# The aggregation steps of a GNN + MoE layer: TensorE reads a table of ring slots and banks, SyncE does the counting and waiting, GpSimd passes on landings four tiles later

## The chip, the cores and the metric

The kernel runs on one core of one Trainium2 chip. The metric is the device time of one execution in microseconds (us); three executions of the kernel before have a median of 1361.55 us (1360.57 to 1361.7). Below, PE is TensorE's matmul, PEld its weight load, DVE is VectorE, ACT is ScalarE, POOL is GpSimd, SP is SyncE. A "q" behind a name (PEldq, POOLq, SPq) is the sequencer of that engine: the part that runs register, semaphore and DMA-issuing instructions in program order.

## What is computed

A layer norm, a relational graph convolution plus a linear attention block, and a mixture of experts. The part that the change touches is the mean over edges in the graph convolution, for 1250 nodes, 40,000 edges sorted by destination and 8 edge types:

```python
h_rel = jnp.einsum('ni,roi->rno', x, W_rel)            # 8 x 1250 x 512
msg   = h_rel[edge_type, src]                          # one row of 512 per edge
seg   = edge_type * N + dst
agg   = segment_sum(msg, seg, num_segments=R * N)      # sum per (type, node)
cnt   = max(segment_sum(ones, seg, num_segments=R * N), 1)
out   = x @ W_self.T + sum over types (agg / cnt) + bias
...
x = x + out + attention(xn)
x = x + moe(layernorm(x))
```

The mixture of experts behind it (8 experts, top 2) needs the finished rows of `x`, so it begins after the last edge has been added.

## The kernel before, in words

**Buckets, tiles, steps.** The destination nodes form 10 groups of 128, and with 8 types there are 80 buckets (`NB`). The kernel sorts the edges by bucket on the chip. The sorted list is cut into 313 tiles of 128 edges (`EC`). A tile that holds the end of a bucket and the start of the next is worked on once for each, so there are 313 + 79 = 392 steps (`STEPS`). The early buckets are large (about 1600 edges, 12 to 13 tiles) and the last ones small (about 200 edges, one and a half tiles), so the number of steps for a tile grows from a little over 1 to about 1.6 in the course of the stage.

**The gather (POOL, L577 to L583).** For each tile POOL issues one indirect DMA that fetches 128 rows of `h_table` (1024 half-precision numbers each: a high and a low part of 512) into one of 8 slots of the ring `msg` (`RING = 8`). From the ninth tile on it first loads one number from `last_i` (the step that ends the use of the slot), waits until `agg_done` has reached it, and raises `gather_turn`; the DMA raises `gathered[slot]` by 16 when it has landed.

**The landing (SP, L459 to L465).** SP waits for the landings in the order of the tiles and raises `tiles_in` by 1 for each. It does nothing else in this stage.

**The step (PE, L896 to L925).** PE multiplies a one-hot matrix (destination within the bucket's 128 nodes, by edge) with the tile's high half and low half (two matmuls of 128 by 512 into one of two banks of `agg`) and with a column of ones (the counts); the third matmul raises `agg_done`. Which slot and which bank a step uses is only known on the chip: `step_pack` holds for every group of 14 steps (`GRP`) one number with the first bank count and 13 bits that say whether a step moves on to the next tile or to the next bucket. PE loads that number every 14 steps into a register and works out in registers, for each step, `banks` (how many banks must have been opened) and `landed` (how many tiles must have landed), waits for `bank_ready` and `tiles_in`, every fourth step for `ohd_ready`, and turns both counts into addresses:

```python
side = pe.snap(banks % 2 * 512)
at = pe.snap(landed % RING * (2 * D))
```

**The one-hots (ACT, L688 to L697).** Two activations for each step, at most 14 steps ahead of `agg_done`; they raise `ohd_ready`.

**The end of a bucket (DVE, L1305 to L1324).** When `agg_done` says that a bucket's last step is done, DVE takes the counts' reciprocal, adds the scaled bank to `x2`, clears the bank and raises `bank_ready`. Then it loads the next bucket's last step from `bucket_end`.

**Other work in the stage.** PE puts the matmuls of the attention and self weights between the steps: after each of them two steps (`steps(2)`), until step 259; the rest of the steps follow alone. What comes next is bound to the end of the stage: DVE adds `base_sb` to `x2` (L1328), then the second layer norm, the router and the experts.

**The tables.** Before the stage, DVE works out `last_i`, `bt_f` (the bucket of each step, L1245), `step_pack` (L1246 to L1250) and the numbers that the sort needs (L1251 to L1254), and then raises `steps_set`, for which ACT's L669 waits.

Of the kernel before, what the change touches and what calls it, by code (L numbers as in the profile page):

```python
# [21 lines left out]
ALU = mybir.AluOpType  # L22
# [6 lines left out]
I32 = mybir.dt.int32  # L29

P = 128


def gnn_moe_kernel(nc, x, src, dst, etype, w_self_t, w_rel_t, gnn_bias, w_q_t, w_k, w_v, w_out, b_out,
                   gate_w, gate_b, w1, b1, w2, b2, out):
    N, D = x.shape
# [8 lines left out]
    EC = EJ + (ETAIL > 0)  # L45
    NB = NT * R
    GRP = 14
    STEPS = EC + NB - 1
    RING = 8
    AHEAD = 6  # L50
    NX = w1.shape[0]
    F = w1.shape[2]
    KF = F // P
    TOPK = 2
    XT_TILES = (TOPK * N + NX * (P - 1)) // P
    EPS = 1e-5
# [25 lines left out]
    with ExitStack() as ctx:  # L82
        def sb(name, shape, dt=F32):
            return ctx.enter_context(nc.sbuf_tensor(name, shape, dt))

        def sem(name):
            return ctx.enter_context(nc.semaphore(name))
# [35 lines left out]
        step_pack = alias("step_pack", [1, STEPS // GRP], I32, spare_at + 26 * P)  # L123
# [22 lines left out]
        work = sb("work", [P, max(ONE_HOTS // 2, RING * D + GRP * P // 2 + 8)])  # L146
# [9 lines left out]
        bias_row = work[:, 0:2 * D].rearrange("p (s d) -> p s d", s=2)  # L156
        bt_f = work[0:1, 0:4 * P]
        turn_f = work[0:1, D:D + STEPS]
        rank_f = work[:, 2 * D:2 * D + 2 * EC].rearrange("p (s j) -> p s j", s=2)
        eq_h = work[:, 4 * D:4 * D + EC].bitcast(BF16).rearrange("p (s j) -> p s j", s=2)  # L160
        bt_junk = work[:, 5 * D - 2 * NB:5 * D + 6 * NB].rearrange("p (m b) -> p m b", m=8)
        zrow = work[:, 6 * D:7 * D]
        powers = work[0:1, 7 * D:7 * D + STEPS].rearrange("p (g n) -> p g n", n=GRP)
        logit_t = work[0:NX, 0:NPAD]
        sums = work[:, 0:STEPS]
# [22 lines left out]
        iota_f = sb("iota_f", [P, 4 * P + 1])  # L188
# [15 lines left out]
        rstd = sb("rstd", [P, NT])  # L204
        gate_sb = sb("gate_sb", [P, KD, NX])
        gate_hi = sb("gate_hi", [P, KD, NX], F32R)
        gate_lo = sb("gate_lo", [P, KD, NX], F32R)
        gb_row = sb("gb_row", [P, NX])
        b2_row = sb("b2_row", [P, 2, D])
# [2 lines left out]
        pick = sb("pick", [P, 2, NT, NX])  # L212
        score = sb("score", [P, NT, NX])
        order = sb("order", [P, NT, NX])
        valid = sb("valid", [P, NT, NX])
        top = sb("top", [P, 2, NT])
        best = sb("best", [P, NT])
# [74 lines left out]
        tiles_in = sem("tiles_in")  # L292
        ndst_ready = sem("ndst_ready")
        dist_ready = sem("dist_ready")
        ohd_ready = sem("ohd_ready")
        agg_done = sem("agg_done")
        bank_ready = sem("bank_ready")
        counted = sem("counted")
        inverted = sem("inverted")
        count_zeroed = sem("count_zeroed")  # L300
# [42 lines left out]
        gathered = [sem(f"gathered{n}") for n in range(RING)]  # L343
# [9 lines left out]
        at = [tiles_at]  # L353
# [70 lines left out]
        def _(sp):  # L424
# [31 lines left out]
                sp.dma_start(t_sb, t_dram.rearrange("(k p) o -> p k o", p=P)).then_inc(mix_in, 16)  # L456


            def tile_landed(k, rounds):  # L459
                sp.wait_ge(gathered[(k + 1) % RING], 16 * rounds)  # L460
                sp.sem_inc(tiles_in, 1)  # L461

            sp.wait_ge(gidx_ready, 1)
            for g in range(EC):
                tile_landed(g % RING, g // RING + 1)  # L465

            def expert_load(i, b):
                e = i * 2 + b
# [30 lines left out]
            for t in range(NT):  # L499
                n = P if t < NT - 1 else TAIL  # L500
# [6 lines left out]
        def _(pool):  # L507
            g = nc.gpsimd
# [64 lines left out]
            pool.wait_ge(gidx_ready, 1)  # L573
            for n in range(4):
                pool.wait_ge(h_stored[n], 16 * (HT // 4))
            for t in range(EC):
                if t >= RING:  # L577
                    last = pool.value_load(last_i[0:1, t - RING:t - RING + 1], min_val=1, max_val=STEPS)
                    pool.wait_ge(agg_done, last)
                    pool.sem_inc(gather_turn, 1)  # L580
                slot = (t + 1) % RING
                g.indirect_dma_start(msg[:, slot, :], None, h_table,  # L582
                                     bass.IndirectOffsetOnAxis(ap=gidx[:, t:t + 1], axis=0)).then_inc(gathered[slot], 16)  # L583


            def split(i, b):
# [16 lines left out]
            for t in range(NT):  # L603
                n = P if t < NT - 1 else TAIL
# [11 lines left out]
            for t in range(NT):  # L616
                n = P if t < NT - 1 else TAIL
# [10 lines left out]
        def _(act):  # L628
# [70 lines left out]
            act.wait_ge(ndst_ready, 1)  # L699
            one_hots(AHEAD)  # L700
            n = 0
# [98 lines left out]
        def _(pe):  # L800
# [90 lines left out]
            last.then_inc(tile_src_done, 1)  # L891


            at_step = [0, None, None, None]

            def steps(n):  # L896

                for t in range(at_step[0], min(at_step[0] + n, STEPS)):
                    i = t % GRP
                    if i == 0:  # L900
                        packed = pe.value_load(step_pack[0:1, t // GRP:t // GRP + 1], min_val=0, max_val=P * ((1 << GRP) - 2) + NB - 1)
                        banks = pe.snap(packed % P + 1)
                        landed = pe.snap((t + 2 - banks) & (4 * P - 1))
                        at_step[1] = packed
                    else:
                        turn = pe.snap(at_step[1] % (2 * P << i))
                        banks = pe.snap(at_step[2] + (turn >= P << i))
                        landed = pe.snap(at_step[3] + (turn < P << i))
                    at_step[2:4] = banks, landed
                    if i == 0:  # L910
                        pe.wait_ge(tiles_in, landed)
                        pe.wait_ge(bank_ready, banks)
                    else:
                        pe.wait_ge(bank_ready, banks)
                        pe.wait_ge(tiles_in, landed)
                    side = pe.snap(banks % 2 * 512)
                    at = pe.snap(landed % RING * (2 * D))
                    if t % 4 == 0:
                        pe.wait_ge(ohd_ready, min(t + 4, STEPS))
                    hot = oh_dst[:, i, :]  # L920
                    mm(agg_flat[:, bass.ds(side, D)], hot, msg_flat[:, bass.ds(at, D)], start=False, stop=False, skip_group_check=True)  # L921
                    mm(agg_flat[:, bass.ds(side, D)], hot, msg_flat[:, bass.ds(at + D, D)], start=False, stop=True, skip_group_check=True)  # L922
                    mm(count_flat[:, bass.ds(side, 1)], hot, ones_h[:], start=False, stop=True, skip_group_check=True  # L923
                       ).then_inc(agg_done, 1)
                at_step[0] += n  # L925

            pe.wait_ge(gidx_ready, 1)
            n = 0
# [171 lines left out]
        def _(dve):  # L1100
            v = nc.vector
            steps = [0]

            def link(ins):

                steps[0] += 1
                ins.then_inc(dve_step, 1)
                dve.wait_ge(dve_step, steps[0])
# [138 lines left out]
            turn = turn_f.rearrange("p (g n) -> p g n", n=GRP)  # L1247
            link(v.tensor_tensor(turn[:, :, 1:GRP], turn[:, :, 1:GRP], powers[:, :, 1:GRP], ALU.mult))
            link(v.tensor_reduce(group_bits[:], turn[:, :, 1:GRP], AX_X, ALU.add))
            v.tensor_tensor(step_pack[:], group_bits[:], bt_f[:, 0:STEPS].rearrange("p (g n) -> p g n", n=GRP)[:, :, 0], ALU.add)  # L1250
            link(v.tensor_scalar(tile_col[:], bt_col[:], float(NB - 1), -1.0, ALU.min, ALU.mult))  # L1251
            link(v.tensor_tensor(tile_col[:], tile_col[:], tilecol[:], ALU.add))
            for m in range(4):
# [53 lines left out]
            for b in range(NB):  # L1307
                t, r = divmod(b, R)
                side = (b + 1) % 2
# [120 lines left out]
            for t in range(NT):  # L1430
                for c in range(TOPK):
                    q = (t * TOPK + c) % BACK
                    n = P if t < NT - 1 else TAIL
# [35 lines left out]
```

## Time and profile before

| | us |
|---|---|
| median of three runs (lowest, highest) | 1361.55 (1360.57, 1361.7) |
| the profiled execution: device time | 1360.97 |
| the profiled execution: span from first to last instruction | 1359.1 |
| first gather starts | 453.89 |
| last gather (the 313th) starts | 865.16 |
| DVE starts to add `base_sb`: the stage is over | 878.65 |

The times in the rows below are from the start of the span. The stage in question takes 425 us of it. Shares of the whole span (PE 79%, DVE 48%, ACT 44%, POOL 49%) say little here, because the stage has two stretches that are limited by different engines; the rows are by stretch. "Idle before" or square brackets name what ended an engine's wait; "issue" means that the engine waited for nothing that the profile shows, which includes the work of its own sequencer.

### The profile page before, as it was taken

The page shows a single profiled execution, that of the slowest core. Times are in us where ns is not written, and L with a number is a line of the kernel's source. Part 1 is how long each engine was busy: PE and PEld are TensorE (multiplying, and loading weights), DVE is VectorE, ACT ScalarE, POOL GpSimd, SP SyncE. Part 2 cuts the span into 40 slices and gives each one's busy share as a digit, 9 for nine tenths or more (in the row PEclk, how much of TensorE's full clock was granted, in tenths as well). Part 3 has the DMA queues.
Part 4 walks back from the last instruction along what each step waited for, and adds up shares of the span by engine and source line. Part 5 has one row for each costly group of instructions (what it writes and reads, how often), then busy time and mean ns, then how long its engine had stood idle before and what let it go on. Part 6 is the DMA issues. An engine that isn't in the chain of part 4 may idle for free.

```text
span 1359.1 us, 20822 instructions
## 1 busy us (share of the span) xinstructions
PE 1074.2 (79%) x4964; PEld 725.5 (53%) x4965; DVE 650.7 (48%) x1394; ACT 603.3 (44%) x1406; POOL 663.2 (49%) x462
## 2 busy tenths in 40 slices
PE   0799999849999687889998666550699998999980
PEld 0677777626666333344444222230478776877860
DVE  6709999997777210012234444664133332333324
ACT  7534443318888566677777877320011111111110
POOL 6095333300000477777776666255537099267006
PEclk9999999969999799999999998865799998999995
DMA  6038332200000877777776666422624374443107
GB/s 229 31 142 292 109 124 86 86 15 16 16 10 15 293 211 211 210 211 211 211 211 188 194 181 180 148 90 102 234 89 144 112 280 156 130 164 122 39 24 226
DMA packets 75408, 195.15 MB, mean 144 GB/s; under 512 B 9756, under 2 KB 10140, under 8 KB 75328
## 3 DMA queue, kind: packets, MB, share of 16 engines
q0 software_dynamic: 29984, 99.39, 24.6%
q1 hardware_dynamic: 37568, 80.60, 16.7%
q10 hardware_dynamic: 7776, 14.16, 3.0%
q8 instruction: 41, 0.67, 0.2%
q14 instruction: 39, 0.32, 0.1%
HBM read 151.31 MB, written 42.81 MB: 143 GB/s over the span
## 4 chain that ended last, share of the span: by engine, by line
PE 46%; DVE 16%; issue 12%; DMA 10%; ACT 7%; POOL 5%; POOLq 2%; DVEq 1%; SPq 0%
DMA work<-h_table,gidx 7%; DVE work L1217 5%; PE bank L805 5%; PE pair L921 5%; PE pair L805 4%; PE bank L807 4%; PE pair L807 4%; PE pair L806 4%; PE bank L806 4%; ACT work L669 4%; PE pair L922 3%; PE bank L850 3%; DVE slot_f L1224 3%; PE bank L851 2%; PE bank L1064 2%
## 5 line engine op out<-in xcount | busy, mean ns | idle before, releaser
L582 POOL DMA_INDIRECT work<-h_table,gidx x313 | 296.5, 947 | 295.5 <-DVE gidx L1300 179.8
L921 PE MATMUL pair<-work 128*128 x392 | 156.3, 399 | 90.4 <-SPq L461 41.6
L693 ACT ACTIVATE dist<-iota_f,ndst 128x128 f32<-128x128 f32 x392 | 153.6, 392 | 33.3 <-PE pair L923 23.8
L695 ACT ACTIVATE work<-dist,ones 128x128 f16<-128x128 f32 x392 | 157.4, 402 | 12.7
L922 PE MATMUL pair<-work 128*128 x392 | 154.4, 394 | 0.0
L776 ACT ACTIVATE hT_hi<-bank 128x512 fp32r<-128x512 f32 x54 | 32.4, 600 | 273.7 <-PE bank L1064 273.7
L1311 DVE TENSOR_SCALAR count_f<-pair,w_scale 128x1 f32<-128x1 f32 x80 | 17.4, 218 | 269.1 <-PE pair L923 269.0
L595 POOL TENSOR_TENSOR weights<-w_raw,weights 128x4096 fp32r<-128x4096 f32 x16 | 144.0, 8997 | 1.3
L921 PEld LDWEIGHTS pair<-work 128*128 128x128 f16 x392 | 37.9, 97 | 195.7 <-issue 193.2
L669 ACT ACTIVATE work<-iota_h,typ_i 128x394 f16<-128x394 f16 x209 | 111.1, 612 | 41.5 <-PE bank L851 23.6
L592 POOL TENSOR_SCALAR weights<-w_raw 128x4096 fp32r<-128x4096 f32 x16 | 58.3, 3645 | 143.8 <-DMA w_raw<-in_w 111.8
L850 PE MATMUL bank<-work 128*128 128x394 f16 x313 | 105.9, 338 | 25.1 <-ACT work L669 25.1
L555 POOL TENSOR_SCALAR wrel_raw<-wrel_raw,w_scale 128x2048 f32<-128x2048 f32 x8 | 44.2, 5526 | 147.6 <-DVE w_scale L1143 97.8
L851 PE MATMUL bank<-work 128*128 128x394 f16 x313 | 104.5, 334 | 0.0
L805 PE MATMUL pair<-wrel_hi,xnT_hi 128*128 128x512 f32 x216 | 96.2, 446 | 8.7 <-POOL wrel_lo L559 8.7
L805 PE MATMUL bank<-weights,hT_hi 128*128 x216 | 92.5, 428 | 6.9 <-POOL weights L595 4.3
L805 PE MATMUL pair<-weights,xT_hi 128*128 x216 | 88.6, 410 | 4.5 <-POOL weights L595 2.8
L807 PE MATMUL pair<-wrel_lo,xnT_hi 128*128 128x512 f32 x216 | 86.7, 402 | 0.0
L806 PE MATMUL pair<-wrel_hi,xnT_lo 128*128 128x512 f32 x216 | 86.2, 399 | 0.0
L807 PE MATMUL pair<-weights,xT_hi 128*128 x216 | 85.9, 398 | 0.0
L807 PE MATMUL bank<-weights,hT_hi 128*128 x216 | 85.9, 398 | 0.0
L806 PE MATMUL pair<-weights,xT_lo 128*128 x216 | 85.8, 397 | 0.0
(265 smaller groups left out, 2241.4 us busy)
## 6 DMA issues: line engine op xcount, KB each, us to landing
w_raw<-in_w SPq DMA_DIRECT2D x16, 2048.0 KB, 11.2
h_table<-stage SPq DMA_DIRECT2D x80, 256.0 KB, 2.0
wrel_raw<-in_w_rel_t SPq DMA_DIRECT2D x8, 1024.0 KB, 7.2
x_slots<-work POOLq DMA_DIRECT2D x1, 6912.0 KB, 27.8
xs<-x_slots ACTq DMA_DIRECT2D x27, 256.0 KB, 2.7
y_slots<-y_sb ACTq DMA_DIRECT2D x27, 256.0 KB, 2.0
work<-h_table,gidx POOLq DMA_INDIRECT x313, 3.7
b_row<-in_b SPq DMA_DIRECT2D x8, 512.0 KB, 4.8
```

What stands on the lines that cost most here:

```text
L582: g.indirect_dma_start(msg[:, slot, :], None, h_table, bass.IndirectOffsetOnAxis(ap=gidx[:, t:t + 1], axis=0)).then_inc(gathered[slot], 16)
L595: g.tensor_tensor(lo[:, 4 * b], raw[:], hi[:, 4 * b].bitcast(F32), ALU.subtract).then_inc(ready, 1)
L669: s.activation(oh_step[:, j % SORT, :], iota_h[:], ACT.Sign, scale=-1.0, bias=step_f[:, j:j + 1]).then_inc(step_fn_ready, 1)
L693: s.activation(dist[:, t % 2, :], iota_f[:, 1:P + 1], ACT.Square, bias=ndst[:, t:t + 1]).then_inc(dist_ready, 1)
L695: s.activation(oh_dst[:, t % GRP, :], dist[:, t % 2, :], ACT.Relu, scale=-1.0, bias=ones[:, 0:1]).then_inc(ohd_ready, 1)
L805: mm(psum, l_hi, w_hi, start=start, stop=False)
L806: mm(psum, l_lo, w_hi, start=False, stop=False)
L807: return mm(psum, l_hi, w_lo, start=False, stop=stop)
L850: mm(bank[5][:, 0:STEPS_IN], row_src[batch % 2][:, :, c], step, start=(j == 0), stop=(j == EC - 1), skip_group_check=True)
L851: mm(bank[6][:, 0:STEPS_IN], row_code[batch % 2][:, :, c], step, start=(j == 0), stop=(j == EC - 1), skip_group_check=True).then_inc(oh_us ...
L921: mm(agg_flat[:, bass.ds(side, D)], hot, msg_flat[:, bass.ds(at, D)], start=False, stop=False, skip_group_check=True)
L922: mm(agg_flat[:, bass.ds(side, D)], hot, msg_flat[:, bass.ds(at + D, D)], start=False, stop=True, skip_group_check=True)
```

## The change

- DVE makes a table `step_at` of 392 pairs of whole numbers: the place of the step's tile in the ring (slot times 1024) and of its bank (0 or 512). These are four more instructions ahead of `steps_set`, and `step_pack` stays.
- PE loads 28 numbers of that table into 28 registers every 14 steps, and for each step waits for one semaphore, `step_ready`, against a constant. Its arithmetic on counts and its waits for `tiles_in`, `bank_ready` and `ohd_ready` are gone.
- SP takes over the counts: for each step it works out `banks` and `landed` from `step_pack` as PE did, waits for `ohd_ready` (every fourth step), `bank_ready` and `tiles_in`, and raises `step_ready`.
- The landings that SP passed on are now passed on by POOL: ahead of gather t it waits for the landing of tile t - 4 (`LAG = 4`) and raises `tiles_in`; the last four landings follow after the last gather.

SP, with the new constant:

```diff
+    LAG = 4
...
-            def tile_landed(k, rounds):
-                sp.wait_ge(gathered[(k + 1) % RING], 16 * rounds)
-                sp.sem_inc(tiles_in, 1)
-
             sp.wait_ge(gidx_ready, 1)
-            for g in range(EC):
-                tile_landed(g % RING, g // RING + 1)
+            for t in range(STEPS):
+                i = t % GRP
+                if i == 0:
+                    packed = sp.value_load(step_pack[0:1, t // GRP:t // GRP + 1], min_val=0, max_val=P * ((1 << GRP) - 2) + NB - 1)
+                    banks = sp.snap(packed % P + 1)
+                    landed = sp.snap((t + 2 - banks) & (4 * P - 1))
+                else:
+                    turn = sp.snap(packed % (2 * P << i))
+                    banks = sp.snap(banks + (turn >= P << i))
+                    landed = sp.snap(landed + (turn < P << i))
+                if t % 4 == 0:
+                    sp.wait_ge(ohd_ready, min(t + 4, STEPS))
+                if i == 0:
+                    sp.wait_ge(tiles_in, landed)
+                    sp.wait_ge(bank_ready, banks)
+                else:
+                    sp.wait_ge(bank_ready, banks)
+                    sp.wait_ge(tiles_in, landed)
+                sp.sem_inc(step_ready, 1)
```

POOL:

```diff
+            def tile_landed(t):
+                pool.wait_ge(gathered[(t + 1) % RING], 16 * (t // RING + 1))
+                pool.sem_inc(tiles_in, 1)
+
             for t in range(EC):
+                if t >= LAG:
+                    tile_landed(t - LAG)
                 if t >= RING:
                     last = pool.value_load(last_i[0:1, t - RING:t - RING + 1], min_val=1, max_val=STEPS)
                     pool.wait_ge(agg_done, last)
...
+            for t in range(EC - LAG, EC):
+                tile_landed(t)
```

PE, in the loop over the steps:

```diff
                     i = t % GRP
                     if i == 0:
-                        packed = pe.value_load(step_pack[0:1, t // GRP:t // GRP + 1], min_val=0, max_val=P * ((1 << GRP) - 2) + NB - 1)
...
-                    if i == 0:
-                        pe.wait_ge(tiles_in, landed)
-                        pe.wait_ge(bank_ready, banks)
-                    else:
-                        pe.wait_ge(bank_ready, banks)
-                        pe.wait_ge(tiles_in, landed)
-                    side = pe.snap(banks % 2 * 512)
-                    at = pe.snap(landed % RING * (2 * D))
-                    if t % 4 == 0:
-                        pe.wait_ge(ohd_ready, min(t + 4, STEPS))
+                        pe.load(place, step_at[0:1, t:t + GRP, :].rearrange("p t c -> p (t c)"))
+                    pe.wait_ge(step_ready, t + 1)
+                    at = pe.snap(place[2 * i], min_val=0, max_val=(RING - 1) * 2 * D)
+                    side = pe.snap(place[2 * i + 1], min_val=0, max_val=512)
```

DVE, behind `step_pack`:

```diff
+            link(v.tensor_tensor(tile_of_step, iota_f[0:1, 1:STEPS + 1], bt_f[:, 0:STEPS], ALU.subtract))
+            link(v.tensor_scalar(bank_of_step, bt_f[:, 0:STEPS], 1.0, None, ALU.add))
+            v.tensor_scalar(step_at[:, :, 0], tile_of_step, RING - 1, 10, ALU.bitwise_and, ALU.logical_shift_left)
+            v.tensor_scalar(step_at[:, :, 1], bank_of_step, 1, 9, ALU.bitwise_and, ALU.logical_shift_left)
```

What stands in a row on two engines, before and after, with the semaphores that are waited for (a wait that stands alone is shown at the next instruction). First PE, one step of the kernel before, from the register work to the counts' matmul:

```order
L914 ISA
L915 ISA [waits bank_ready]
L921 ISA [waits tiles_in]
L921 ISA
L921 MATMUL pair<-work 128x512
L922 ISA
L922 MATMUL pair<-work 128x512
L923 REGISTER_ALU
L923 MATMUL pair<-ones_h,work 128x1
```

The same on PE after the change, for the first step of a group of 14, so with the load:

```order
L928 TENSOR_LOAD step_at
L930 ISA [waits step_ready]
L933 MATMUL pair<-work 128x512
L934 ISA
L934 MATMUL pair<-work 128x512
L935 REGISTER_ALU
L935 MATMUL pair<-ones_h,work 128x1
```

Four sequencer instructions ahead of the first matmul have become one, and every fourteenth step has the load of 28 registers ahead of it. Next POOL, from the first gather to the ninth in the kernel before:

```order
L582 DMA work<-h_table,gidx 128x1024 [waits h_stored2,h_stored1,h_stored3,h_stored0,gidx_ready]
L582 DMA work<-h_table,gidx 128x1024 x7
L578 TENSOR_LOAD last_i
L578 ISA x2
L582 DMA work<-h_table,gidx 128x1024 [waits agg_done]
```

And POOL after the change, again from the first gather to the ninth:

```order
L606 DMA work<-h_table,gidx 128x1024 [waits h_stored2,h_stored1,h_stored3,h_stored0,gidx_ready]
L606 DMA work<-h_table,gidx 128x1024 x3
L606 DMA work<-h_table,gidx 128x1024 [waits gathered1]
L606 DMA work<-h_table,gidx 128x1024 [waits gathered2]
L606 DMA work<-h_table,gidx 128x1024 [waits gathered3]
L606 DMA work<-h_table,gidx 128x1024 [waits gathered4]
L602 TENSOR_LOAD last_i [waits gathered5]
L602 ISA x2
L606 DMA work<-h_table,gidx 128x1024 [waits agg_done]
```

The wait for the landing four tiles back stands ahead of the load of `last_i`, so the load, its two register instructions and the wait for `agg_done` come after that landing.

## Rows read from the trace of the kernel before

**Rows 1.** Engines by stretch: us, PE, PEld, DVE, ACT, POOL busy, clock, DMA, GB/s.

```profile
466.00:700.00 234.00, 201.91 (x913) 100.18 (x910) 46.09 (x140) 164.93 (x461) 177.03 (x188) 0.99 0.73 211
```

**Rows 2.** POOL's timeline: start, us, engine, line, operation, wait; first, ninth, last gather.

```profile
453.89 1.10 POOL L582 DMA_INDIRECT work<-h_table,gidx  x1 [179.80 <-DVE gidx L1300]
...
464.07 0.95 POOL L582 DMA_INDIRECT work<-h_table,gidx  x1 [0.30 <-issue]
...
865.16 0.95 POOL L582 DMA_INDIRECT work<-h_table,gidx  x1 [1.75 <-PE pair L923]
```

**Rows 3.** PE's timeline: two steps that follow a long matmul, two in the late stretch.

```profile
467.06 0.38 PE L921 MATMUL pair<-work 128*128 x1
...
467.52 0.38 PE L921 MATMUL pair<-work 128*128 x1
...
800.97 0.39 PE L921 MATMUL pair<-work 128*128 x1 [0.33 <-issue]
...
801.88 0.39 PE L921 MATMUL pair<-work 128*128 x1 [0.30 <-DVE pair L1322]
```

**Rows 4.** PE's sequencer, lines L901 and L911: ns min/median/max, first and last start.

```profile
L901 PEldq TENSOR_LOAD <-step_pack x28: 300/305/491, 453.6 to 861.3; - x28
...
L911 PEldq MOVE  x28: 29/29/37, 454.7 to 862.1; - x28
```

**Rows 5.** Busy time 740 to 860, of PE's L921 (steps) and POOL's L582 (gathers).

```profile
740.00:860.00 120.00, 48.73 (x118) 11.34 (x118) 0.94 0.66 186
...
740.00:860.00 120.00, 79.37 (x85) 0.94 0.66 186
```

**Rows 6.** POOL's sequencer, 600 to 606 and 804 to 808: L578's load, L580's wait.

```profile
L578 POOLq TENSOR_LOAD <-last_i x6: 287/288/296, 600.1 to 605.6; - x6
...
L578 POOLq TENSOR_LOAD <-last_i x1: 288/288/288, 804.1 to 804.1; - x1
...
L580 POOLq EVENT_SEMAPHORE  x2: 17/17/17, 804.7 to 807.2; - x2
```

**Rows 7.** POOL's timeline: the gather behind the wait that ended at 807.2.

```profile
807.91 0.94 POOL L582 DMA_INDIRECT work<-h_table,gidx  x1 [1.39 <-PE pair L923]
```

**Rows 8.** Gathers from issue to landing; gathers of 453.5:458.9, 458.9:462, 466:700, 860:866, in order.

```profile
DMA to landing us min/median/max: 6.2/6.3/6.3
...
DMA to landing us min/median/max: 4.7/5.2/5.8
...
DMA to landing us min/median/max: 3.3/3.7/5.3
...
DMA to landing us min/median/max: 3.4/3.4/3.5
```

**Rows 9.** The same for four gathers each: first and last of 47 stretches from 466.40.

```profile
DMA to landing us min/median/max: 3.6/3.7/3.9
...
DMA to landing us min/median/max: 3.6/3.7/3.7
```

**Rows 10.** The instructions' DMA queue, 466 to 700: packets, MB, share of the 16 engines.

```profile
q8 instruction: 13, 0.21, 0.4%
```

**Rows 11.** Timelines: DVE ahead of the sort, ACT that waits for it, DVE later.

```profile
297.33 0.55 DVE L1246 TENSOR_TENSOR work<-work 1x391 f32<-1x391 f32 x1
...
300.88 4.22 ACT L669 ACTIVATE work<-iota_h,typ_i 128x394 f16<-128x394 f16 x8 [17.81 <-issue]
...
445.98 0.36 DVE L1288 TENSOR_SCALAR part_i<-code_i 128x392 int32<-128x392 int32 x1
```

**Rows 12.** DVE's timeline at the end of the stage: two buckets' ends, the add.

```profile
866.78 0.22 DVE L1311 TENSOR_SCALAR count_f<-pair,w_scale 128x1 f32<-128x1 f32 x1 [1.37 <-PE pair L923]
...
868.74 0.22 DVE L1311 TENSOR_SCALAR count_f<-pair,w_scale 128x1 f32<-128x1 f32 x1
...
878.65 0.67 DVE L1328 TENSOR_TENSOR x<-x,base_sb 128x512 f32<-128x512 f32 x1
```

**Rows 13.** Waits of SP's queue: us in total, times, longest.

```profile
SPq L461 <- DMA work<-h_table,gidx: 408.4, 313, 10.6
```

More of the change, by code:

```diff
@@ L158, in gnn_moe_kernel @@
         turn_f = work[0:1, D:D + STEPS]
+        tile_of_step = work[0:1, 2 * D:2 * D + STEPS].bitcast(I32)
+        bank_of_step = work[0:1, 3 * D:3 * D + STEPS].bitcast(I32)
         rank_f = work[:, 2 * D:2 * D + 2 * EC].rearrange("p (s j) -> p s j", s=2)
@@ L214, in gnn_moe_kernel @@
         order = sb("order", [P, NT, NX])
+        step_at = sb("step_at", [1, STEPS, 2], I32)
         valid = sb("valid", [P, NT, NX])
@@ L297, in gnn_moe_kernel @@
         bank_ready = sem("bank_ready")
+        step_ready = sem("step_ready")
         counted = sem("counted")
@@ L891, in _ @@
             last.then_inc(tile_src_done, 1)
-            at_step = [0, None, None, None]
+            at_step = [0]
+            place = [pe.alloc_register(f"place{n}") for n in range(2 * GRP)]
             def steps(n):
@@ L900, in steps @@
                     if i == 0:
-                        packed = pe.value_load(step_pack[0:1, t // GRP:t // GRP + 1], min_val=0, max_val=P * ((1 << GRP) - 2) + NB - 1)
-                        banks = pe.snap(packed % P + 1)
-                        landed = pe.snap((t + 2 - banks) & (4 * P - 1))
-                        at_step[1] = packed
-                    else:
[L906 to L909, printed above, removed]
-                    if i == 0:
-                        pe.wait_ge(tiles_in, landed)
-                        pe.wait_ge(bank_ready, banks)
-                    else:
-                        pe.wait_ge(bank_ready, banks)
-                        pe.wait_ge(tiles_in, landed)
-                    side = pe.snap(banks % 2 * 512)
-                    at = pe.snap(landed % RING * (2 * D))
-                    if t % 4 == 0:
-                        pe.wait_ge(ohd_ready, min(t + 4, STEPS))
+                        pe.load(place, step_at[0:1, t:t + GRP, :].rearrange("p t c -> p (t c)"))
+                    pe.wait_ge(step_ready, t + 1)
+                    at = pe.snap(place[2 * i], min_val=0, max_val=(RING - 1) * 2 * D)
+                    side = pe.snap(place[2 * i + 1], min_val=0, max_val=512)
                     hot = oh_dst[:, i, :]
```

## The prediction

> **What bounds the kernel now.** I read the stage from its two ends inwards: gathers first, then steps. From the first gather at 453.89 to the last at 865.16 [rows 2] lie 312 intervals of 1.318 us in the mean, but they are of two kinds. From 466 to 700 POOL starts 188 gathers in 234 us, one every 1.25 us, each 0.94 us of busy time [rows 1]; with a pause of 0.30 us ahead of it, as the ninth has [rows 2]. In this stretch POOL is the bound, and PE, though busy for 202 of 234 us with steps and the long matmuls between them, keeps up. From 740 on the picture turns: 85 gathers and 118 steps in 120 us [rows 5], so 1.41 us a gather and 1.02 us a step. There PE sets the pace, not with its array but with its sequencer: two steps in a row stand 0.91 us apart, while the same three matmuls take 0.46 us where the register work was done under a long matmul [rows 3]. After the last gather another 13.5 us pass until DVE adds `base_sb` [rows 2, 12], because PE has several tiles in hand.
>
> **What the change takes away.** PE's register work and its waits, so about 0.45 us of each step of the late stretch. PE then needs 118 x 0.46 = 54 of 120 us there and ceases to be the bound. What is late next is what this forecast turns on: POOL, and on POOL the new wait.
>
> **The wait on POOL.** Ahead of gather t POOL now waits for the landing of gather t - 4, and behind that wait stand, in order, the load of `last_i`, two register instructions, the wait for `agg_done` and the gather; everything that waits for tiles waits for that. Before, nothing on POOL depended on a landing. POOL starts four gathers in 4 x 1.251 = 5.0 us. The new chain for the same four is: landing, then restart. The restart is in the trace, at a place where POOL stood in its wait for `agg_done`: from the load's start at 804.1 to the wait's end at 804.7 are 0.6 us, and from a wait that ended at 807.2 to its gather at 807.91 another 0.7 [rows 6, 7]; with the new wait's own instruction I take 1.35 us (1.3 to 1.4). The landing takes 3.7 us in the median from the gather's start, 3.3 to 5.3 [rows 8]. 3.7 + 1.35 = 5.05: at the median the two are level, and every landing slower than 3.65 makes POOL late by the difference. POOL can't make that good, since 1.251 us is its fastest.
>
> So the slowest landing of each four counts. I read it for 47 stretches of 5.005 us with four gathers each, the first and the last of which are shown [rows 9]: in 34 it is 3.7 to 3.9 (mean 3.78), in 13 it is 4.1 to 5.3, mean of all 3.99. In the same 234 us one queue moved 13 packets of instructions of 16 KB each [rows 10], one for each slow four; that is a reading, and nothing in the sum hangs on it. With gathers further apart landings get a little faster (3.4 at the end, where they come slowly [rows 8]); for a pace that is 5% slower I take off 0.05. A four costs 3.99 - 0.05 + 1.35 = 5.29 us, in place of 5.0 in the early stretch and 5.6 in the late one. That is the main term: the early stretch loses, the late one wins.
>
> **The sum**, against the profiled execution (1360.97, which is 0.6 under the median of the runs):
> 1. DVE's table: four instructions on 392 numbers, right ahead of what ACT waits for at 300.88 (its idle time before is 17.81 us, so nothing covers them) [rows 11]. 0.55 us for a row of that kind in f32, 0.36 to 0.40 for whole numbers, with two waits between: +1.8 (1.3 to 2.7).
> 2. First gathers: the fifth waits for the first landing, 453.89 + 6.3 + 0.75 = 460.9; it lands some 4.9 us later (between 5.8 and 4.7 [rows 8], as the load that slows them is ending), so the ninth starts at 465.8 + 1.35 = 467.2 in place of 464.07 [rows 2].
> 3. The other 304 gathers are 76 fours: 76 x 5.29 = 402, the last starts at 869.0 in place of 865.16: +3.8 with term 2.
> 4. Tail: landing 3.4 [rows 8], two semaphores and the issue 0.3, a step 0.65, a bucket's end on DVE 1.96 [rows 12], and 0.7 for the bucket before it: 7.0 in place of 13.5: -6.5.
>
> Together -0.9, so 1360.1; moved by half of the 0.6 to the median, **1360.5 us**. Of that 0.1 us in landing or restart is worth 76 x 0.1 = 7.6 us; the case's own range is 1352 to 1369.
>
> **What I cost at nothing.** SP: the arithmetic that took PE at most 0.45 us a step is 392 x 0.45 = 176 us on an engine that waited 408 us for landings [rows 13]; it can be done ahead of the waits. One more semaphore in the way to PE (under 0.2 us) delays PE, not POOL: a slot is needed again eight gathers later, 10 us, and a landing, two steps and a bucket's end take under 7. POOL's added instruction itself (17 ns [rows 6]) is covered: its sequencer comes round every 1.10 us (605.6 - 600.1 for five) against 1.25 of the engine; uncovered it would be 313 x 17 ns = 5 us.
>
> **PE's load of 28 registers** has no row. A load of one takes 0.305 us, setting a register 29 ns [rows 4]. The low end is 0.3 us, the high end 28 x 0.305 = 8.5. I take 0.305 + 27 x 0.029 = 1.1, nearest to the row of the move, because one instruction pays the way to memory once: 28 loads, 31 us, under PE's idle time in both stretches. The Trainium skill speaks against this ("Runtime: NRT & Kernel Launch", section "Instruction fetch mechanics"): there a register load takes about 200 ns a register even in bulk, for loads from HBM. By it the load would be some 5.6 us and the sum near that of the first rival; no row here shows more than one register at a time.
>
> **Rival 1, slower: the registers come one after the other.** Place: PE, every 14 steps. For it: 0.305 us for one number is mostly a way to memory, and nothing says that 28 numbers share it. Against: it is one instruction. From 466 to 700 there are 17 loads; at 1.32 us a gather the 188 gathers take 248 us, PE's work 202, so it begins to count at 46 / 17 = 2.7 us a load. At 5.5 us, the middle of what lies above, the stretch grows by 17 x 5.5 - 46 = 48 us; the late stretch takes it (54 + 8.5 x 5.5 = 101 of 120): 1360.5 + 48 = 1409. At 8.5 us it is 99 more in the early stretch and some 14 in the late one, 1474. Chance 0.32. The Trainium skill's rule above would be this case.
>
> **Rival 2, faster: the wait is met in time.** Landings of 3.6 and a restart of 1.2 or less give under 5.0; then POOL runs at 1.251 throughout: 304 x 1.251 = 380 in place of 402, 1338.5; if only the slow landings count, about 1350. For it: the margin is 0.05 us at the median. Against: 13 of 47 fours are late by 0.4 or more whatever the restart is. Chance 0.11.
>
> **Rival 3: the step isn't shortened.** If SP passes a step on no faster than PE worked it out (0.91 us), the late stretch stays as it is, and the early one loses 188 x 0.07 = 13, with the table 1376. Against: SP's work lies ahead of its waits. Chance 0.05.
>
> **The chances.** The forecast's case has 0.52, and it lies so near to nothing that I split it 0.17 faster, 0.21 within 0.2% (2.7 us, about what a measurement here can tell from no change), 0.14 slower. Rivals 1 and 3 are slower (0.37), rival 2 faster (0.11). Faster 0.28, same 0.21, slower 0.51: the likeliest single time lies near no change, most of the chance above it. For 8 in 10 the range goes down to 1346, which leaves out most of rival 2 (0.08), and up to 1420, which leaves out loads over some 6 us (0.11).
>
> **What would show it.** In the trace after: starts of gathers in the early stretch, in the mean 1.32 us apart and no longer even, with a longer gap behind each late landing (1.25 and even: rival 2); in the late stretch 1.32 too, not 1.41, and PE's steps about 0.46 us apart when several are ready; the load of 28 registers at about 1 us (above 2.7: rival 1, and PE without idle time from 466 to 700); the last gather near 870.8 and 7 us from there to the add of `base_sb`; ACT's L669 starting near 302.7. The forecast is wrong if POOL's idle time ends on landings nowhere, or if PE is the engine that POOL still waits for.

## The result, and the profile after

| | before | after |
|---|---|---|
| median of five (lowest to highest), us | 1360.57 (1358.7 to 1361.7) | 1368.04 (1366.97 to 1370.01) |
| ratio, 95% interval | | 1.0058 [1.0044, 1.0073] |
| profiled execution: device time, span | 1360.97, 1359.1 | 1368.04, 1366.4 |
| first, ninth, last gather start | 453.89, 464.07, 865.16 | 455.82, 468.19, 878.87 |
| DVE starts to add `base_sb` | 878.65 | 886.58 |

The change makes the kernel 0.6% slower. In the changed kernel the gather is L606, POOL's wait for a landing L596, its load of `last_i` L602, its wait for `agg_done` L604; a step's matmuls on PE are L933 to L935, PE's load of 28 registers L928, and SP raises `step_ready` in L483.

Busy time of the engines in the early stretch, columns as in [rows 1]:

```profile
466.00:700.00 234.00, 186.74 (x845) 91.11 (x843) 40.03 (x124) 153.85 (x429) 166.30 (x176) 0.99 0.69 198
```

The same from 740 to 860, of POOL's L606 alone and then of PE's L933 alone (with PEld), which answer to [rows 5]:

```profile
740.00:860.00 120.00, 81.48 (x87) 0.91 0.66 189
...
740.00:860.00 120.00, 50.87 (x123) 12.47 (x122) 0.91 0.66 189
```

The early stretch has 176 gathers in place of 188, so 1.33 us each; the late one 87 in place of 85, 1.38 each. What was lost early did not come back late. POOL's timeline (start, us, engine, line, operation, idle before and what ended it) at the ninth gather, in two places between, and at the last:

```profile
468.19 0.95 POOL L606 DMA_INDIRECT work<-h_table,gidx  x1 [0.34 <-DMA work<-h_table,gidx]
...
500.61 0.95 POOL L606 DMA_INDIRECT work<-h_table,gidx  x1 [0.68 <-PE pair L935]
501.86 0.95 POOL L606 DMA_INDIRECT work<-h_table,gidx  x1 [0.31 <-issue]
503.11 0.95 POOL L606 DMA_INDIRECT work<-h_table,gidx  x1 [0.30 <-DMA work<-h_table,gidx]
504.36 0.95 POOL L606 DMA_INDIRECT work<-h_table,gidx  x1 [0.30 <-DMA work<-h_table,gidx]
505.70 0.95 POOL L606 DMA_INDIRECT work<-h_table,gidx  x1 [0.39 <-DMA work<-h_table,gidx]
...
605.99 0.95 POOL L606 DMA_INDIRECT work<-h_table,gidx  x1 [0.30 <-DMA work<-h_table,gidx]
609.63 0.94 POOL L606 DMA_INDIRECT work<-h_table,gidx  x1 [2.70 <-issue]
...
878.87 0.95 POOL L606 DMA_INDIRECT work<-h_table,gidx  x1 [0.30 <-DMA work<-h_table,gidx]
```

Before the change, the idle time of the early stretch was 0.30 us, set by "issue", as at the ninth gather [rows 2]. Now landings set the pace. The five gathers from 500.61 show the chain that the prediction described: the gather of 500.61 landed at 504.28 (3.67 us later), and the gather four later starts 1.42 us behind that, at 505.70. What POOL's sequencer does in these 1.42 us (the wait for the landing, the load, the wait for `agg_done`; durations in ns, then first and last start):

```profile
L596 POOLq EVENT_SEMAPHORE  x1: 17/17/17, 504.3 to 504.3; - x1
...
L602 POOLq TENSOR_LOAD <-last_i x1: 297/297/297, 504.4 to 504.4; - x1
...
L604 POOLq EVENT_SEMAPHORE  x1: 17/17/17, 505.0 to 505.0; - x1
```

The gather at 609.63 is something else: 2.70 us idle, ended by "issue". The part on the pauses of POOL's sequencer comes back to it.

PE's timeline at two steps of the early stretch that were ready:

```profile
700.05 0.39 PE L933 MATMUL pair<-work 128*128 x1
...
700.52 0.38 PE L933 MATMUL pair<-work 128*128 x1
```

The loads of 28 registers on PE's sequencer, all of the stage (ns min/median/max, first and last start):

```profile
L928 PEldq TENSOR_LOAD <-step_at x28: 1871/1876/2070, 455.6 to 872.2; - x28
```

ACT's timeline where it waits for the tables:

```profile
302.49 1.65 ACT L695 ACTIVATE work<-iota_h,typ_i 128x394 f16<-128x394 f16 x3 [19.41 <-issue]
```

DVE's timeline at the end of the stage: the starts of the last two buckets' ends, and the add of `base_sb`:

```profile
882.71 0.22 DVE L1327 TENSOR_SCALAR count_f<-pair,w_scale 128x1 f32<-128x1 f32 x1
...
884.66 0.22 DVE L1327 TENSOR_SCALAR count_f<-pair,w_scale 128x1 f32<-128x1 f32 x1
...
886.58 1.87 DVE L1344 TENSOR_TENSOR x<-x,base_sb 128x512 f32<-128x512 f32 x3
```

Steps that are ready follow 0.47 us apart; the load takes 1.88 us; ACT starts 1.61 us later than in [rows 11]; and the last buckets' ends follow on DVE without a pause, 1.95 us each.

### The profile page after: what moved, and what is told of

Read it like the earlier page. It is cut to its first block, busy times and chain, and to the rows that moved or that the text cites. A ratio compares the mean times of both kernels' runs of the same rounds, so it can differ in the third digit from the quotient of the medians.

```text
span 1366.4 us, 20742 instructions
## 1 busy us (share of the span) xinstructions
PE 1063.5 (78%) x4964; PEld 720.8 (53%) x4965; DVE 652.8 (48%) x1398; ACT 597.5 (44%) x1406; POOL 663.3 (49%) x462
## 4 chain that ended last, share of the span: by engine, by line
PE 37%; DMA 20%; DVE 15%; issue 13%; ACT 6%; POOL 5%; POOLq 3%; DVEq 1%; SPq 0%
DMA work<-h_table,gidx 17%; DVE work L1229 5%; PE bank L831 5%; PE pair L831 4%; PE pair L832 4%; PE pair L833 4%; PE bank L833 4%; PE bank L832 4%; ACT work L695 4%; DVE slot_f L1236 3%; PE bank L876 2%; POOLq L602 2%; PE bank L877 2%; PE bank L1076 2%; ACT count_junk L666 2%
## 5 line engine op out<-in xcount | busy, mean ns | idle before, releaser
L606 POOL DMA_INDIRECT work<-h_table,gidx x313 | 296.5, 947 | 309.1 <-DVE gidx L1316 181.6
L933 PE MATMUL pair<-work 128*128 x392 | 156.3, 399 | 105.6 <-SPq L483 92.3
L933 PEld LDWEIGHTS pair<-work 128*128 128x128 f16 x392 | 38.8, 99 | 201.8 <-issue 189.1
```

What stands on the lines that cost most here:

```text
L606: g.indirect_dma_start(msg[:, slot, :], None, h_table, bass.IndirectOffsetOnAxis(ap=gidx[:, t:t + 1], axis=0)).then_inc(gathered[slot], 16)
```

## The experiments

**Theory A**: the loss sits on POOL. The new wait takes from POOL's sequencer its lead over its own engine; from then on every late landing and every pause of the sequencer delays all later gathers. **Theory B**: the loss sits on PE and SP (the load, the lower granted clock, 0.91 from 740 to 860 against 0.94 before, one more semaphore), so that slots come free later. Times are medians; the ratios are to the kernel before on the same chip.

**The distance of the wait: 6 and 5 in place of 4.**

```diff
-    LAG = 4
+    LAG = 6
```

> The changed kernel with LAG = 6 in place of 4, nothing else. Theory A (the wait for the landing of tile t - 4 on POOL is what is lost: it takes away POOL's sequencer's run-ahead, so that each late landing or pause of the sequencer delays all later gathers): the landing of six gathers back lies some 7.5 us back, landings take 3.7 to 5.3 plus 1.4 of restart, so hardly a gather waits; intervals in the mean 1.26 in place of 1.356, the last gather starts near 850 in place of 878.9, time 1341 (1336 to 1348). Theory B (the loss sits on PE and SP: the load of 28 registers at 1.9 us, the lower clock behind it, one more semaphore, so that slots come free later): no change, 1366 (1363 to 1370).

Measured: 1341.34 us, ratio 0.9862 [0.9845, 0.9878]. The last gather starts at 846.66, the mean interval from the ninth on is 1.258 us. POOL's waits from 466 to 846 (what ended them: us in total, times, longest) in the changed kernel:

```profile
POOL work L606 <- DMA work<-h_table,gidx: 49.9, 139, 0.9
POOL work L606 <- PE pair L935: 41.7, 80, 2.9
POOL work L606 <- issue: 22.4, 63, 2.7
```

The same with 6:

```profile
POOL work L606 <- issue: 59.7, 190, 1.5
POOL work L606 <- PE pair L935: 32.3, 106, 0.3
POOL work L606 <- DMA work<-h_table,gidx: 2.1, 7, 0.3
```

Together that is 114.0 us of idle time ahead of 282 gathers, then 94.1 ahead of 303, and landings have all but gone from the list. The entries of PE name the semaphore that came last, not always what held POOL: by the rows of its sequencer, no wait for `agg_done` held in the changed kernel (0 of the 304 gathers from the tenth on; 103 before), and none holds a gather that starts late with 6. One number, two away, is worth 26.7 us; PE's and SP's part is the same in both kernels. Theory B falls.

```diff
-    LAG = 4
+    LAG = 5
```

> The changed kernel with LAG = 5. Theory A: a gather is late only where a landing takes over 5 x 1.251 - 1.41 = 4.85 us or where POOL's sequencer pauses: intervals 1.26 to 1.27 in the mean, last gather near 853, time 1343 (1338 to 1350). Theory B: 1366 (1363 to 1370).

Measured: 1347.05 us, 0.9898 [0.9881, 0.9914]; mean interval 1.279, above what was expected, last gather at 856.11. At this distance the pauses still show.

**The other side: 7.**

```diff
-    LAG = 4
+    LAG = 7
```

> LAG = 7. Theory 'the further back the better': as LAG = 6, 1339 to 1343. Theory A with its other side: a landing is passed on only when POOL's sequencer comes to the gather seven later, and the gather after that waits for that tile's steps (agg_done); landing passed on to SP 0.3, steps 0.5 to 1.4, then 0.73 to the gather: waits for agg_done come back, 1.3 us a gather or more where a tile has two steps; 1350 to 1375.

Measured: 1356.9 us, 0.997 [0.9958, 0.9983]. A landing is now passed on 3.5 us late in the median (0.9 with 6, at once with 4), and of the 41 gathers from the tenth on that start late (over 1.28 us behind the one before), 36 stand behind a wait for `agg_done` that was not yet met; with 6 two start late, and neither does. So there is a best distance between too near and too far.

**The load ahead of the wait.**

```diff
+                if t >= RING:
+                    last = pool.value_load(last_i[0:1, t - RING:t - RING + 1], min_val=1, max_val=STEPS)
                 if t >= LAG:
                     tile_landed(t - LAG)
                 if t >= RING:
-                    last = pool.value_load(last_i[0:1, t - RING:t - RING + 1], min_val=1, max_val=STEPS)
                     pool.wait_ge(agg_done, last)
```

> The changed kernel with LAG = 4, but POOL loads last_i ahead of the wait for the landing, not behind it. Theory A: 0.58 us (load to wait, from the trace of the changed kernel) go out of the restart, 1.41 becomes 0.83; four gathers then cost 3.9 + 0.83 = 4.75 at the median, under 5.0; only landings over 4.17 us still count, and pauses of the sequencer: 18 us less, time 1350 (1343 to 1356). Theory B: 1367 (1364 to 1370).

Measured: 1351.72 us, 0.9937 [0.992, 0.9953]. From landing to gather it is now 0.87 us in place of 1.42: 16.3 us for an order of two instructions, as theory A had it. With a distance of 6 the same edit has nothing left to win:

```diff
-    LAG = 4
+    LAG = 6
...
+                if t >= RING:
+                    last = pool.value_load(last_i[0:1, t - RING:t - RING + 1], min_val=1, max_val=STEPS)
                 if t >= LAG:
                     tile_landed(t - LAG)
```

> LAG = 6 and POOL's load of last_i ahead of the wait for the landing. LAG = 6 alone left 2.0 us of its 304 intervals above 1.251, so there is nothing more to win on POOL: 1339 to 1343, the same as LAG = 6 within 0.2 %. If it is faster than 1337, the tail is shorter too (POOL's restart mattered outside of the intervals).

Measured: 1342.42 us, 0.9862 [0.9846, 0.9878].

**POOL's part alone,** at both distances: the kernel before, with this in POOL's loop and SP's loop taken out.

```diff
             for t in range(EC):
+                if t >= LAG:
+                    tile_landed(t - LAG)
                 if t >= RING:
```

> The kernel before with one part of the change alone: POOL passes on the landings (four gathers later), SP does nothing in the stage, PE works out and waits as before, no table. Theory A: the early stretch loses as in the changed kernel, 1.33 in place of 1.25 us a gather, some 15 us by 700; then PE's sequencer (1.02 us a step) is the bound as before and gives nothing back: last gather near 880, time 1375 (1369 to 1382). Theory B (nothing is lost on POOL): 1361 (1359 to 1364).

> POOL passes on the landings six gathers later, SP idle, PE and tables as in the kernel before. Theory A: at this distance POOL loses nothing, so the early stretch runs at 1.25 us a gather again, and PE's sequencer (1.02 us a step) is the bound in the late stretch as before: 1361 (1357 to 1366); the 20 us between this and LAG = 6 of the changed kernel are what PE's shorter step is worth. If the later passing on of a landing keeps tiles from PE: over 1366.

Measured: 1381.22 us, 1.0152 [1.0135, 1.0169], with 4; 1363.9 us, 1.0026 [1.0016, 1.0037], with 6. With the rest of the runs that makes a table:

| landings passed on by | PE's step as before | PE's step from the table |
|---|---|---|
| SP | 1360.5 | not tried |
| POOL, 4 later | 1381.2 | 1368.0 |
| POOL, 6 later | 1363.9 | 1341.3 |

Read downwards: the wait on POOL costs 21 us at distance 4 and 3.5 at 6. Read across: the shorter step, its table paid, is worth 13 us at 4 and 23 at 6. The change is a loss of 21 and a gain of 13.

**The price of PE's load.** Three loads in a row were to make it 5.6 us:

```diff
                         pe.load(place, step_at[0:1, t:t + GRP, :].rearrange("p t c -> p (t c)"))
+                        pe.load(place, step_at[0:1, t:t + GRP, :].rearrange("p t c -> p (t c)"))
+                        pe.load(place, step_at[0:1, t:t + GRP, :].rearrange("p t c -> p (t c)"))
```

> The changed kernel (LAG = 4), PE's load of the 28 registers issued three times in a row, so 5.6 us in place of 1.9 every 14 steps: what rival 1 of the prediction feared. By rival 1's working (PE's idle time in the early stretch, 234 - 187 us busy - 17 loads x 1.9 = 15, then each further us counts): 17 x 3.7 - 15 = 48 us more early and some 10 late, time 1410 to 1430. Theory A with the load's own time under PE's wait for tiles: a step that comes late delays only the slot's next use, which is eight gathers away; at most 12 us, 1368 to 1380.

Measured: 1369.21 us, 1.0063 [1.0044, 1.0081]. This says nothing on the load: two of three write registers that are written again before they are read, and the built program has only one left (its trace has 28 loads of 1.88 us, as the changed kernel's). It is the changed kernel once more. A second load whose registers are used does stay:

```diff
-                    if i == 0:
-                        pe.load(place, step_at[0:1, t:t + GRP, :].rearrange("p t c -> p (t c)"))
+                    if i % 7 == 0:
+                        first = t - i
+                        pe.load(place, step_at[0:1, first:first + GRP, :].rearrange("p t c -> p (t c)"))
```

> The changed kernel (LAG = 4), but PE loads the 28 registers of a group of 14 steps a second time ahead of its eighth step: 56 loads of 1.9 us in place of 28. Rival 1's working (PE's idle time in the early stretch after the 17 loads that are there, 234 - 187 - 32 = 15 us, then each further us counts): 17 x 1.9 - 15 = 17 us more, 1385 (1378 to 1392). If a load is hidden under the matmuls that are already queued and under PE's wait for tiles: 1367 to 1372.

Measured: 1371.22 us, 1.0079 [1.0062, 1.0096]: some 3 us for 28 more loads of 1.88 us each, and the interval overlaps that of the changed kernel. The 17 us that was expected by rival 1's working stands on a miscount: from 466 to 700 the changed kernel makes 14 loads, not 17, and with 14 the working gives 5 to 6 us (28 x 1.88 - 47). So the time alone hardly tells the two answers apart; the trace does. In that stretch PE's matmuls ran in 27.5 of the 52.7 us of loads, and no wait for `agg_done` held POOL, so the steps that came late did not delay a gather.

**A load of half the size.** To make the pause on PE shorter, 14 registers every 7 steps, at distance 6:

```diff
-                    if i == 0:
-                        pe.load(place, step_at[0:1, t:t + GRP, :].rearrange("p t c -> p (t c)"))
+                    if i % 7 == 0:
+                        pe.load(place[2 * i:2 * i + 14], step_at[0:1, t:t + 7, :].rearrange("p t c -> p (t c)"))
```

> LAG = 6, PE loads 14 registers every 7 steps in place of 28 every 14. From 1.876 us for 28 and 0.305 for one: 58 ns for each further register, so 1.06 us a load, 2.1 in place of 1.9 for 14 steps. POOL is the bound, so the time stays: 1339 to 1343. If the pause of 1.9 us is what lowers PE's clock behind it, the granted clock from 702 on goes up from 0.95 and the tail of 10.3 us gets 1 to 2 us shorter.

Measured: 1376.33 us, 1.0126 [1.0102, 1.015], 35 us more than with one load of 28. The expectation missed, and the loads themselves show why (PE's sequencer: ns min/median/max, first and last start):

```profile
L928 PEldq TENSOR_LOAD <-step_at x56: 1333/2441/3356, 455.5 to 882.3; - x56
```

The loads alternate: 1.34 us ahead of the first step of a group, 3.34 ahead of the eighth, which begins 56 bytes further in the table. 8 and 6 steps in place of 7 and 7, at distance 6, make every load begin on a multiple of 16 bytes from the table's start:

```diff
-                    if i == 0:
-                        pe.load(place, step_at[0:1, t:t + GRP, :].rearrange("p t c -> p (t c)"))
+                    if i in (0, 8):
+                        upto = 8 if i == 0 else GRP
+                        pe.load(place[2 * i:2 * upto], step_at[0:1, t:t + upto - i, :].rearrange("p t c -> p (t c)"))
```

> LAG = 6, PE loads 16 registers ahead of the first and 12 ahead of the ninth step of a group, in place of 14 and 14, where the second load took 3.34 us and the first 1.34. If the place in memory was the cause (it began 8 bytes off a multiple of 16; here every load begins on one): both loads 1.2 to 1.5, 2.7 for 14 steps, time 1341 to 1350. If the later registers are the cause: the second load at 2.8 or more, over 4 for 14 steps, time 1360 to 1375.

Measured: 1339.38 us, 0.9851 [0.9835, 0.9868]. The loads of this kernel, in the same view:

```profile
L929 PEldq TENSOR_LOAD <-step_at x56: 845/987/1300, 454.0 to 849.3; - x56
```

16 registers take 1.11 us, 12 take 0.85. So it is not the later registers as such. That leaves the place in memory, though the length of the loads and their first register changed with it. This kernel and the one with LAG = 6 alone beat both kernels of the case; the two can't be told apart. The bad loads are at the same time the test of rival 1: 4.7 us of loads in 14 steps did cost 35 us, and 49 of the 53 gathers that start late there stand behind a wait for `agg_done` that was not met, so there POOL did wait for PE. PE's mean granted clock was 0.91 from 466 to 700 in place of 0.99, so more of the stretch ran at the lower of its two levels (1.2 in place of 2.4 GHz); what part of the 35 us that is was not told apart (window row of the bad kernel):

```profile
466.00:700.00 234.00, 191.96 (x827) 92.31 (x825) 38.34 (x119) 150.35 (x419) 164.72 (x174) 0.91 0.69 196
```

**The pauses of POOL's sequencer.** The gather at 609.63 is number 113 (from 0). In it and in number 219, in the changed kernel and in every other one with distance 4, 3.3 us or more lie between the sequencer's wait for `agg_done` and the gather, in place of 0.74. The trace of the kernel before has the same pause: there 3.8 us lie between two of the sequencer's loads, 1.1 elsewhere (ns min/median/max, first and last start, 590.7 to 594.7):

```profile
L578 POOLq TENSOR_LOAD <-last_i x2: 287/288/288, 590.8 to 594.6; - x2
```

And yet the engine's gathers at that place of the kernel before stand 1.25 us apart (POOL's timeline; number 113 is at 595.50):

```profile
594.25 0.95 POOL L582 DMA_INDIRECT work<-h_table,gidx  x1 [0.30 <-issue]
595.50 0.95 POOL L582 DMA_INDIRECT work<-h_table,gidx  x1 [0.30 <-issue]
596.76 0.95 POOL L582 DMA_INDIRECT work<-h_table,gidx  x1 [0.30 <-issue]
```

The same gather, number 113, with distance 6 (596.97):

```profile
594.50 0.95 POOL L606 DMA_INDIRECT work<-h_table,gidx  x1 [0.30 <-issue]
596.97 0.94 POOL L606 DMA_INDIRECT work<-h_table,gidx  x1 [1.53 <-issue]
598.22 0.95 POOL L606 DMA_INDIRECT work<-h_table,gidx  x1 [0.30 <-issue]
```

Before, the sequencer was some three gathers ahead there, and that covered the pause; with distance 6 it covers half of it, with 4 nothing (609.63 above). Number 219 is another matter. There the sequencer of the kernel before had no lead: its wait for `agg_done` ended at 728.67, when the engine had already started gather 218. So the pause stood open on the engine before the change too, 3.68 us from gather to gather (the second row names PE, though that wait was long over):

```profile
728.32 0.94 POOL L582 DMA_INDIRECT work<-h_table,gidx  x1 [0.31 <-PE pair L923]
732.00 0.94 POOL L582 DMA_INDIRECT work<-h_table,gidx  x1 [2.73 <-PE pair L923]
```

With distance 6 this gather comes 1.86 us behind the one before it. What the pauses hang on, instructions or gathers, was tried with two more semaphore instructions for each gather:

```diff
                     pool.sem_inc(gather_turn, 1)
+                    pool.sem_inc(spare, 1)
+                    pool.sem_inc(spare, 1)
```

> The changed kernel (LAG = 4) with two more semaphore instructions on POOL for each gather (eight in place of six). In the changed kernel POOL's sequencer pauses 0.31 us every 21.3 gathers and 2.5 us ahead of the gathers numbered 113 and 219 (from 0), in every run at the same ones. If the pauses hang on the count of instructions: 0.31 us every 16 gathers, and the long ones near 86 and 166 (and 246). If on the count of gathers: again at 113 and 219. The time goes up by 313 x 2 x 17 ns = 11 us at most where the restart gets longer by it, 1368 to 1381.

Measured: 1387.07 us, 1.019 [1.0173, 1.0207], over the 1381 that I had as the most. Both answers are right, each for one kind: the small pauses of 0.31 us now come every 16 gathers (before 21.3; 128 instructions in both cases), and the long ones are again at 113 and 219. And the instructions cost more than their rows show. POOL's timeline of this kernel in a quiet place:

```profile
600.86 0.94 POOL L609 DMA_INDIRECT work<-h_table,gidx  x1 [0.41 <-issue]
602.21 0.94 POOL L609 DMA_INDIRECT work<-h_table,gidx  x1 [0.40 <-issue]
603.56 0.95 POOL L609 DMA_INDIRECT work<-h_table,gidx  x1 [0.40 <-PE pair L938]
```

1.35 us apart, though no landing is late: now the sequencer's own round is longer than the engine's 1.25. From the wait for `agg_done` to the gather it is 0.90 us in place of 0.74, so 0.08 us for each of the two, not 17 ns.

## Why the prediction failed where it did

The forecast was 1360.5; measured were 1368.0, slower, as its chances had it most likely (0.51), but by the mechanism of the forecast and not by that of rival 1 or 3. Since 0.37 of the 0.51 stood on those two, it was for the greater part luck that the likeliest direction came true; the time itself stood for no change. The sum has two slips that nearly cancel: 467.2 + 402 is 869.2, not 869.0, and 1360.1 with half of 0.6 is 1360.4. By its terms:

**Term 1, the table:** +1.8 forecast, +1.6 measured (302.49 against 300.88). Right, though one pair of traces tells it only to about 1 us: in the 11 with the table this start lies at 301.0 to 302.5, in the 3 without at 299.8 to 300.9; the means are 1.7 apart.

**Term 2, the first gathers:** the ninth 13.3 us behind the first forecast, 12.4 measured (455.82 to 468.19). Right to within 0.9.

**Term 3, the other 304 gathers:** 76 fours of 5.29, 402 us; measured 410.7 (468.19 to 878.87). This is the step that failed, with +8.6 us somewhat more than the whole miss of 7.9 against the 1360.1 of the sum (the other terms and the rest of the span come to -0.7 together). The idea was right: the new wait binds, early and late, and landing plus restart is what a four costs. The size was not. I followed the chain back from the last gather: where a gather starts 1.25 us behind the one before it, to that one; where it waited for its landing, to the gather four before. Over 306 gathers that gives 82 intervals at the engine's 1.251, 55 fours through a landing, and 4 other intervals. Against 306 / 4 x 5.29 = 404.7 the sum of 413.2 is made of:

- the two long pauses, 2 x 2.6: +5.2. The prediction did not have them. They were in the trace of the kernel before: number 113 on the sequencer alone, which I read only for its round of 1.10 us [rows 6], while I took the even 1.25 of the engine for a proof that nothing pauses; number 219 openly on the engine;
- eight small pauses of 0.32 on the chain: +2.6, not in the prediction either;
- the restart, 1.42 in place of 1.35, at 55 fours: +3.6;
- the landing that counts, 3.99 in place of 3.94: +2.6;
- 86 intervals that no landing set, 21.5 fours at 5.04 in place of 5.29: -5.4. Where a four is in time, the engine's pace counts and not the mean.

The prediction itself had said that 0.1 us in landing or restart is 7.6 us; it had no term for the pauses of the sequencer, of which its lead had covered number 113 and those of the early stretch.

**Term 4, the tail:** 7.0 forecast, 7.7 measured (878.87 to 886.58), 13.5 before. Right but for one thing: not one bucket's end and a bit, but four of them in a row on DVE, 1.95 us each, set it. With distance 6 it is 10.3 us: there four such ends start behind the last gather, with one wait of 0.94 us for PE between them.

**What was costed at nothing.** SP's arithmetic and the added semaphore: right, since with distance 6 POOL keeps 1.258 us with both in place. POOL's added instruction: covered, as said, but it is some 0.1 us and not 17 ns: the sequencer's round went from 1.10 to 1.19, and 0.06 is what is left under 1.25.

**The load of 28 registers:** 1.1 forecast within 0.3 to 8.5, 1.88 measured, under the 2.7 from which it was to count. (The 2.7 took 17 loads from 466 to 700; the trace of the kernel before has 15 there, so 46 / 15 = 3.1.) From 12, 16 and 28 registers (0.85, 1.11, 1.88) a further register costs 64 ns. The Trainium skill ("Runtime: NRT & Kernel Launch", section "Instruction fetch mechanics") gives some 200 ns a register for loads from HBM; for these loads from on-chip memory the trace has a third of that. Rival 1 was therefore out. Its mechanism exists: at 4.7 us in 14 steps PE was the engine that POOL waited for; at 3.75 us it was not, and the cost was some 3 us.

**Rival 2** would have needed a restart of 1.2 or less. Load first (0.87) came near it: 1351.7, where rival 2 had 1350 for slow landings alone.

**Rival 3:** out; from 450 to 890 SP waited 255.6 us for landings that POOL passes on, and steps that were ready stood 0.47 us apart on PE, not 0.91.

## What to carry to other kernels

An engine that runs evenly may owe this to a sequencer that is some instructions ahead; a wait put into its queue takes that lead away, so read the sequencer's own rows for pauses that the lead hides today (and the engine's rows for those that it does not), and price them at full length. Put such a wait as far back as the ring allows without making the next wait the late one (here six of eight slots, worth 27 us against four), and everything that does not depend on it ahead of it. When a change has a part that costs and a part that gains, a table of both parts, each alone and together, shows what a small sum hides: here 21 us against 13.

## What the runs showed of the hardware that I had not expected

- POOL's sequencer pauses at two kinds of places that were the same in every run: about 0.31 us every 128 instructions (every 21.3 gathers of six, every 16 of eight), and 3.1 us between two of its instructions ahead of gathers 113 and 219, whatever the number of instructions. Behind each of the small pauses that can be told from waits (10 in the trace of the changed kernel, 19 in that with eight instructions) a packet of 8 KB on an instruction queue (q14) starts 1.0 to 2.3 us later; 8 KB are 64 bytes for each of 128 instructions. That speaks for the refilling of instructions, but no run tests it, and what causes the long ones was not shown.
- A load of registers from on-chip memory costs 64 ns for each further register where it begins on a multiple of 16 bytes of the table and is a multiple of 16 long. 14 registers (56 bytes) took 1.34 us there and 3.34 us when they began 8 bytes off; which of length and start makes the 1.34 was not told apart.
- A semaphore instruction that its row shows with 17 ns adds 0.08 us to the sequencer's round.
